# Part of the causal mask in spare contraction rows, and bias plus rest added ahead by GpSimd in the expert stage

## What was changed

In the attention, `qst` and `kst` grow from 75 to 128 rows. Rows 75 to 127 hold the mask's entries for 53 of the 128 places of a diagonal block, and both are loaded once at the start, as rows 64 to 127, of 16 x 256 columns each. The mask's own matmul therefore covers only the first 75 columns of each diagonal block. Where a matmul of 256 columns covered a diagonal block and another, it is now two of 128, since only the diagonal one may use the mask rows. Before each half of the heads is loaded, `SyncE` sets the three rows of the maximum in `qst` to zero.

In the expert stage GpSimd adds bias and rest of a tile (`rest`) two tiles ahead; VectorE adds that to the second matmul's output and writes `sum_out`; GpSimd stores it, taking the token numbers straight from `tile_in`. The buffers `tile_in`, `ztT` and `sum_out` go from 6 to 8, and the load of tile t + 8 waits until tile t is stored. The scatters of the two halves of a sequence get a semaphore each, so the second no longer waits for the first to land.

```diff
@@ -22,7 +22,7 @@
 ROW = 2 * D + 1
 NOBODY = 2 * NTOK
 MASKED = -1e38
-DEEP = 6
+DEEP = 8
 PLAN = 16
 SAVES = 3 * 16
@@ -114,8 +114,10 @@
         krot = two("krot", [P, T, D])
         part = two("part", [P, PARTS, 2 * S], bf16)
         res = two("res", [P, 2 * S])
-        qst = two("qst", [ROWS, H * S], bf16)
-        kst = two("kst", [ROWS, H * S], bf16)
+        qst = two("qst", [P, H * S], bf16)
+        kst = two("kst", [P, H * S], bf16)
         nmax = two("nmax", [P, HG, T])
         mres = two("mres", [P, HG * T])
         nmp = two("nmp", [P, P], bf16)
...
@@ -386,11 +374,14 @@
             def stack_qk(b, p, g):
+                if isinstance(b, int) and b == 0 and g == 0:
+                    sp.wait_ge(rest_loaded, 4 * 16)
                 if g == 0:
                     sp.wait_ge(qk_saved, SAVES * (b + 1))
                 else:
                     sp.wait_ge(exp_filled, past(12 * (b - 1)))
                 cols = slice(g * HG * S, (g + 1) * HG * S)
+                sp.dma_start(qst[p][STACK:ROWS, cols].bitcast(u32), dram["no_max"]).then_inc(qk_spread[g], 16)
                 for a in range(PARTS):
                     to = slice(PARTS * HD * a, PARTS * HD * (a + 1))
                     sp.dma_start(qst[p][to, cols], dram["q_parts"][p, a:a + PARTS].rearrange("i (d n) -> (i d) n", d=HD)[:, cols]
@@ -437,13 +428,14 @@
                 pad = sp.value_load(pad_u[0:1, e:e + 1], min_val=0, max_val=E * REGION - P)
                 sp.dma_start(zs[bass.ds(pad, P), :], pad_row[:, :]).then_inc(pad_stored, 16)
             sp.wait_ge(pad_stored, 16 * (E + 1))
-            sp.wait_ge(row_scattered, 2 * 16 * B)
+            for t in range(T):
+                sp.wait_ge(row_scattered[t], 16 * B)
             sp.wait_ge(plan_ready, PLAN)
             def load_tile(t, k, i):
                 row = sp.value_load(start_u[0:1, bass.ds(t, 1)], min_val=0, max_val=E * REGION)
                 if later(t, DEEP):
-                    sp.wait_ge(row_ready, t - DEEP + 1)
+                    sp.wait_ge(out_stored[k], 16 * i)
                 sp.dma_start(tile_in[k][:, :], zs[bass.ds(row, P), :]).then_inc(tile_loaded[k], 16)
             tile_steps(sp, load_tile)
...
@@ -522,13 +515,13 @@
             def scatter_waits(b, t):
                 pool.wait_ge(slot_ready, 5 * (b + 1))
                 pool.wait_ge(acc_ready, 2 * (b + 1))
-                if later(b, 1) or t:
-                    pool.wait_ge(row_scattered, 16 * (2 * b + t))
+                if later(b, 1):
+                    pool.wait_ge(row_scattered[t], 16 * b)
             def scatter(b, p, t):
                 pool.indirect_dma_start(dram["by_expert"], bass.IndirectOffsetOnAxis(slot_u[p][:, t:t + 1], 0),
-                                        rows[p][:, t, :], None).then_inc(row_scattered, 16)
+                                        rows[p][:, t, :], None).then_inc(row_scattered[t], 16)
             def step(s, r):
                 f, g_, o_, w = r % 2, (r + 1) % 2, r % 2, (r + 1) % 2
@@ -579,28 +572,33 @@
             tokens = pool.to_reg(NTOK - 1)
             by_token = out.rearrange("b s d -> (b s) d")
-            def store(k):
-                pool.indirect_dma_start(by_token, bass.IndirectOffsetOnAxis(out_row[k][:, 0:1], 0), sum_out[k][:, :],
-                                        None, bounds_check=tokens, oob_is_err=False).then_inc(out_stored[k], 16)
+            def store(t, k):
+                pool.indirect_dma_start(by_token, bass.IndirectOffsetOnAxis(tile_in[k][:, 2 * D:ROW].bitcast(u32), 0),
+                                        sum_out[k][:, :], None, bounds_check=tokens, oob_is_err=False
+                                        ).then_inc(out_stored[k], 16)
             def add_rest(t, k, i):
-                pool.wait_ge(y_ready, t + 1)
-                if later(t, DEEP):
-                    pool.wait_ge(out_stored[k], 16 * i)
-                tt(sum_out[k][:, :], y[k % 2][:, :], tile_in[k][:, D:2 * D], ALU.add).then_inc(sum_ready, 1)
-                if later(t, 1):
-                    pool.wait_ge(sum_ready, t)
-                    pool.wait_ge(row_ready, t)
-                tt(out_row[k][:, :], tile_in[k][:, 2 * D:ROW].bitcast(u32), none[:, :], ALU.add).then_inc(row_ready, 1)
-                if later(t, 1):
-                    store((k - 1) % DEEP)
-            tile_steps(pool, add_rest)
-            pool.wait_ge(row_ready, NT)
-            pool.wait_ge(sum_ready, NT)
-            store((NT - 1) % DEEP)
+                e = pool.value_load(expert_u[0:1, bass.ds(t, 1)], min_val=0, max_val=E - 1)
+                pool.wait_ge(tile_loaded[k], 16 * (i + 1))
+                if later(t, 2):
+                    pool.wait_ge(sum_ready, t - 1)
+                tt(rest[k % 4][:, :], tile_in[k][:, D:2 * D], b2b[:, bass.ds(e, 1), :].rearrange("p o d -> p (o d)"),
+                   ALU.add).then_inc(rest_ready, 1)
+            def turn_out(t, k, i):
+                if more(t, 2):
+                    add_rest(t + 2, (k + 2) % DEEP, i + (k + 2) // DEEP)
+                else:
+                    pool.wait_ge(sum_ready, t + 1)
+                store(t, k)
+            pool.wait_ge(plan_ready, PLAN)
+            add_rest(0, 0, 0)
+            add_rest(1, 1, 0)
+            tile_steps(pool, turn_out)
         @block.scalar
@@ -742,8 +740,8 @@
                           (taken, "region"), (token, "token"), (steps128, "steps128"), (tile_no, "tile_no"), (b1c, "b1c"),
                           (b2b, "b2b")):
                 act.dma_start(t_[tuple(slice(None) for _ in t_.shape)], dram[n]).then_inc(late_loaded, 16)
-            for t_ in kst:
-                act.dma_start(t_[STACK:ROWS, :].bitcast(u32), dram["ones_k"]).then_inc(late_loaded, 16)
+            for t_, n in ((kst[0], "kst_rest"), (qst[0], "qst_rest"), (kst[1], "kst_rest"), (qst[1], "qst_rest")):
+                act.dma_start(t_[P // 2:P, :].bitcast(u32), dram[n]).then_inc(rest_loaded, 16)
             act.wait_ge(lnb_filled, 1)
             copy(wkv[L:L + 1, :], m1[L:L + 1, 0:2 * D]).then_inc(bias_ready, 1)
             act.wait_ge(setup, 16)
@@ -1121,21 +1119,21 @@
                 if more(t):
                     fetch(t + 1, k + 1)
                 if later(t, 1):
-                    add_bias(t - 1, k + 1)
-            def add_bias(t, k):
-                e = dve.value_load(expert_u[0:1, bass.ds(t, 1)], min_val=0, max_val=E - 1)
+                    add_up(t - 1, (k - 1) % DEEP, i + (k - 1) // DEEP)
+            def add_up(t, k, i):
                 dve.wait_ge(down_filled, t + 1)
-                if later(t, 2):
-                    dve.wait_ge(sum_ready, t - 1)
-                dve.tensor_tensor(y[k % 2][:, :], ps_max[k % 2][:, 0:D], b2b[:, bass.ds(e, 1), :].rearrange("p o d -> p (o d)"),
-                                  ALU.add).then_inc(y_ready, 1)
+                dve.wait_ge(rest_ready, t + 1)
+                if later(t, DEEP):
+                    dve.wait_ge(out_stored[k % DEEP], 16 * i)
+                dve.tensor_tensor(sum_out[k % DEEP][:, :], ps_max[k % 2][:, 0:D], rest[k % 4][:, :],
+                                  ALU.add).then_inc(sum_ready, 1)
             dve.wait_ge(moe_loaded, 2 * 16)
             fetch(0, 0)
             tile_steps(dve, half_relu)
-            add_bias(NT - 1, NT - 1)
+            add_up(NT - 1, (NT - 1) % DEEP, (NT - 1) // DEEP)
         @block.tensor
@@ -1196,7 +1194,7 @@
             def max_chunk(b, p, g, c):
                 n = 12 * b + 6 * g + c
                 if c == 0:
-                    pe.wait_ge(qk_spread[g], 2 * PARTS * 16 * (b + 1))
+                    pe.wait_ge(qk_spread[g], (2 * PARTS + 1) * 16 * (b + 1))
                 pe.wait_ge(max_read, past(n - 1))
                 bank = ps_max[c % 2]
                 t, nh, h0 = (0, 4, 4 * c) if c < 2 else (1, 2, 2 * c - 4)
@@ -1204,9 +1202,13 @@
                 v = bank[:, :].rearrange("p (h k) -> p h k", h=nh)
                 for i in range(nh):
                     col = (g * HG + h0 + i) * S
-                    mm(bank[:, i * w:(i + 1) * w], qst[p][0:STACK, col + t * P:col + (t + 1) * P],
-                             kst[p][0:STACK, col:col + w], start=(i == 0), stop=False)
-                mm(v[:, :, t * P:(t + 1) * P], ident16[:, :], mask16[:, 0:1, :].broadcast_to((P, nh, P)),
+                    q = slice(col + t * P, col + (t + 1) * P)
+                    if t == 1:
+                        mm(bank[:, i * w:i * w + P], qst[p][0:STACK, q], kst[p][0:STACK, col:col + P],
+                           start=(i == 0), stop=False)
+                    mm(bank[:, i * w + t * P:(i + 1) * w], qst[p][:, q], kst[p][:, q],
+                       start=(i == 0 and t == 0), stop=False)
+                mm(v[:, :, t * P:t * P + ROWS], ident16[:, :], mask16[:, 0:1, 0:ROWS].broadcast_to((P, nh, ROWS)),
                    start=False).then_inc(max_filled, 1)
             def exp_chunk(b, p, g, c):
@@ -1220,9 +1222,12 @@
```

(36 more changed lines are left out.)

## What the kernel has to compute

```python
def attn(h, Wq, bq, Wk, bk, Wv, bv):              # landmark attention on layernorm(x)
    q, k, v = softmax(h @ Wq + bq), softmax(h @ Wk + bk), h @ Wv + bv
    kl = k.reshape(B, 64, S // 64, D).mean(2)
    mid = einsum('bkl,bld->bkd', einsum('bkd,bld->bkl', kl, k), k * v)
    return einsum('bqk,bkd->bqd', einsum('bqd,bkd->bqk', q, kl), mid)

def ffn(x):                                        # also on layernorm(x)
    h = rmsnorm(x)
    q = heads(h @ Wq.T); lat = layernorm(h @ Wdkv.T)
    k, v = heads(lat @ Wuk.T), heads(lat @ Wuv.T)  # 16 heads of 8
    q, k = rope(q), rope(k)
    s = where(causal, q @ k.T / sqrt(8), -inf)
    x = x + (softmax(s) @ v) @ Wo.T
    z = rmsnorm(x)
    top = argmax(z @ gate_w.T + gate_b)            # one of 4 experts for each token
    return x + relu(z @ W1[top].T + b1[top]) @ W2[top].T + b2[top]

xn = layernorm(x)                                  # x is (16, 256, 128), float32
return x + attn(xn) + ffn(xn)
```

## The kernel as it stood

| | |
|---|---|
| time, median of 3 runs | 537.98 us (537.49 to 540.71) |
| time of the profiled execution | 538.46 us |
| its span in the profile | 536.6 us |
| busy in the span: PE, DVE, ACT, POOL | 459.7, 367.2, 295.5, 289.3 us |
| busy in 60 to 412 us (352 us): PE, DVE, ACT, POOL | 336.15, 278.56, 214.05, 192.32 us; granted clock 0.99 |
| busy in 450 to 520 us (70 us): PE, DVE, ACT, POOL | 68.05, 41.94, 51.12, 50.11 us; granted clock 0.96 |
| first tile of the expert stage on PE; last store issued by POOL | 450.28 us; 528.55 us |

### Profiler output for the unedited kernel

How to read it: one execution, slowest core, us unless ns; L and a number is a source line. 1 busy time by engine, 2 the same in 40 slices (tenths; PEclk the granted TensorE clock), 3 DMA queues, 4 the chain that set the end, 5 groups by cost and what they waited for, 6 DMA issues and landing times.

```text
span 536.6 us, 13968 instructions
## 1 busy us (share of the span) xinstructions
PE 459.7 (86%) x4085; PEld 326.3 (61%) x4085; DVE 367.2 (68%) x1217; ACT 295.5 (55%) x802; POOL 289.3 (54%) x446
## 2 busy tenths in 40 slices
PE   0677899999999999889999999999898714999991
PEld 0345566675666667466666666666654414999981
DVE  4345758887887888768888778887776341666661
ACT  1233556576565656646656656666554412777760
POOL 4265444564757465445657574564602330678884
PEclk9997999999999999989999999999998955999996
DMA  5014523415243351505142442515230522232320
GB/s 160 0 45 95 128 77 75 121 32 140 61 112 90 73 127 44 141 24 139 39 124 75 97 105 68 126 42 124 75 86 11 179 73 66 74 95 89 91 81 17
DMA packets 42104, 45.86 MB, mean 85 GB/s; under 512 B 8679, under 2 KB 35372, under 8 KB 41778
## 3 DMA queue, kind: packets, MB, share of 16 engines
q1 hardware_dynamic: 36636, 37.32, 27.7%
q0 software_dynamic: 2656, 6.31, 3.4%
q10 hardware_dynamic: 2748, 1.43, 1.0%
HBM read 29.29 MB, written 15.55 MB: 84 GB/s over the span
## 4 chain that ended last, share of the span: by engine, by line
PE 56%; DVE 11%; issue 9%; ACT 7%; POOL 6%; DMA 6%; SPq 2%; DVEq 1%; POOLq 0%; ACTq 0%
PE m L1144 16%; PE ps_max L1144 12%; PE ps_exp L1144 10%; PE ps_pv L1144 9%; DMA by_expert<-rows,slot_u 3%; POOL out L585 3%; ACT eqk L665 2%; DVE nmax L865 2%; ACT eqk L664 2%; DVE x1b L900 1%; PE m L1300 1%; POOL sum_out L457 1%; PE m L1191 1%; DMA tile_in<-by_expert 1%; PE m L1172 1%
## 5 line engine op out<-in xcount | busy, mean ns | idle before, releaser
L865 DVE TENSOR_REDUCE nmax<-ps_max 128x2 f32<-128x512 f32 (+1 forms) x192 | 130.8, 688 | 61.2 <-PE ps_max L1144 58.6
L652 ACT ACTIVATE prob<-ps_exp 128x512 f32<-128x512 f32 x192 | 114.9, 599 | 79.5 <-PE ps_exp L1144 78.1
L1144 PE MATMUL ps_max<-kst,qst 72*128 72x256 bf16 (+1 forms) x512 | 75.4, 249 | 3.2 <-DMA kst<-k_parts 2.3
L1144 PE MATMUL ps_exp<-qst,kst 75*128 75x128 bf16 (+1 forms) x512 | 74.4, 247 | 0.2
L1144 PE MATMUL ps_pv<-prob,vals 128*32 128x128 f32 (+1 forms) x1024 | 68.4, 340 | 0.0
L1144 PE MATMUL ps_max<-mask,ident 128*128 128x256 bf16 (+1 forms) x192 | 60.6, 315 | 0.0
L1144 PE MATMUL ps_exp<-mask,ident 128*128 128x256 bf16 (+1 forms) x192 | 59.8, 311 | 0.0
L457 POOL TENSOR_TENSOR kh<-eqk,sk 128x256 f32<-128x256 f32 x16 | 9.8, 612 | 92.3 <-DVE sk L855 92.3
L1144 PEld LDWEIGHTS ps_exp<-qst,kst 75*128 75x128 bf16 x512 | 44.9, 99 | 12.2 <-issue 1.2
L530 POOL DMA_INDIRECT by_expert<-rows,slot_u x32 | 33.6, 1050 | 34.2 <-DVE slot_u L949 26.8
L1144 PEld LDWEIGHTS ps_max<-kst,qst 72*128 72x128 bf16 x512 | 42.8, 102 | 10.4 <-issue 3.6
(11 more groups left out here) (177 smaller groups left out, 1063.5 us busy)
## 6 DMA issues: line engine op xcount, KB each, us to landing
qst<-q_parts SPq DMA_DIRECT2D x96, 96.0 KB
kst<-k_parts SPq DMA_DIRECT2D x96, 96.0 KB
tile_in<-by_expert SPq DMA_DIRECT2D x35, 128.5 KB, 2.1
q_parts<-part SPq DMA_DIRECT2D x16, 192.0 KB
k_parts<-part SPq DMA_DIRECT2D x16, 192.0 KB
x_in<-in_x SPq DMA_DIRECT2D x16, 128.0 KB, 2.2
q_parts<-part SPq DMA_DIRECT2D x16, 128.0 KB
prob<-in_w SPq DMA_DIRECT2D x2, 1024.0 KB, 4.8
```

The source lines that it names most:

```text
L652: act.activation(dst, src, ACT.Exp).then_inc(exp_ready, 1)
L865: dve.tensor_reduce(dst, src, axis=AX.X, op=ALU.max, negate=True).then_inc(max_read, 1)
L1144: return pe.matmul(o_, lhsT, rhs, start=start, stop=stop)
```

## Forecast, written ahead of the run

The prediction took PE to bound the steady attention and POOL to set the expert stage's pace late. Its terms (attention, scatters, expert stage, start loads) summed as 538 - 16 - 2 - 3 + 1 = 518 us, range 507 to 530.

## On the chip

Change in run time: -2.5%.

The kernel after the change takes 525.57 us (median, 523.81 to 526.52) against 538.42 us: a ratio of 0.975 [0.972, 0.978]. A second pairing gave 526.34 us against 541.1 us, a ratio of 0.972 [0.969, 0.976]. The prediction was 518 us, 507 to 530.

The account below looks back on a forecast made before the run.

Parts of the forecast that it names:

- The expert term (3 us): Expert stage: POOL sets the pace, which hardly changes; only the hole after the sixth tile closes with eight buffers, saving 3 us.
- The attention term (16 us): Attention: fewer mask columns on PE save 23 us in all; waits and fixed order swallow part, leaving 16 us.
- The scatters (2 us): Change of stages: the last sequence's two scatters overlap without the wait between them, saving about 2 us.
- The loads at the start (1 us): Start of the kernel: the longer loads cost about 1 us, since the DMA engines are idle soon after.
- The strongest rival: Attention: 512 extra matmuls' weight loads don't hide, adding 51 us against 23, about 562 us; slower was given 0.04.

## Review

### Why the prediction was right, with two terms mis-sized

The change made the kernel 12.9 us faster where 20 us were forecast, with the time inside the range. That is in part luck: a term that was far too large and one that was too small partly cancelled, and the reading behind each fell short. TensorE was taken as the limit of the attention, where VectorE stood right behind it, and GpSimd as that of the expert stage, where VectorE set the pace.

- **The gain comes from two parts, the expert stage and the mask.** With the mask part undone, the rest of the change alone measured 0.986 [0.983, 0.989] of the time before, 7.9 us; the mask part alone 0.985 [0.982, 0.989], also 7.9 us. In the traces the expert stage is 7.7 to 8.1 us shorter where the clock returned equally late at its start, and the attention 3.9 to 5.8 us where one early step ran at the same clock. The forecast had 3 and 16 us. The two parts' 15.8 us lie above the 12.9 and 14.8 us of the whole change in its two measurements, but within the intervals.
- **In the expert stage VectorE set the pace before.** Its round for a tile held no wait for another engine and took 2.02 us, 0.7 us of it in two gaps at register loads; TensorE's was 1.89 us. GpSimd only followed: in the first 31 tiles its sum began 0.08 to 0.20 us after VectorE's add had ended, and where VectorE's adds came faster, at the end, its round of sum, copy of the row numbers and store took 1.79 us. The change takes a load from VectorE, and the tiles came 1.924 us apart instead of 2.048, about 3.6 us over 30 tiles. Putting the load alone back into the changed kernel returned 3 to 5 us by the timed runs and 2.5 us by the trace.
- **The other half of the stage's gain lies at its end.** From the 34th tile to the last store it took 12.5 us before and 8.2 us after. There GpSimd counts: before, its sums of the last tiles queued behind its stores, and from the start of VectorE's last add to the last store it took 3.83 us; with bias and rest added ahead it took 1.44 us. This is read from the traces and was not tried alone, nor were the eight buffers, with which a wait for a load before the last tile (0.93 us in one trace of the kernel before) is gone.
- **The expert term (3 us) failed at three steps.** It took GpSimd for the engine that sets the pace, and so held that the pace would hardly change, since an add stays on each engine. It read a hole from the chain of waits, where a tile's load stood with 4.00 us; on TensorE that hole, before the eleventh tile, was 1.0 us long, and the second trace of the kernel before doesn't have it. And it counted instructions without asking which of them still stand between a tile's second matmul and its store.
- **The attention term (16 us) failed at the step from TensorE's columns to time**, because VectorE was as near to being the limit. That TensorE pays by column, and that cutting 256 columns into two of 128 is nearly free, was right: four matmuls of 128 columns take 0.23 us where two of 256 took 0.22, and the mask's matmul fell from 0.22 to 0.13 us. Yet the steady step fell only from 23.5 to 23.3 us, and the attention by 3.3 and 4.1 us in two pairs of traces. The columns came back as waits: TensorE's listed waits for VectorE in twelve steps rose from under 1 us to 5.6 us. Three runs show that VectorE set the step after the change, and that the two engines had been limits side by side before. With VectorE's maxima taken over a quarter of the columns, and no other instruction changed, the step with the mask change was 22.35 us and without it 23.23 us, and the attention 12.2 us shorter with it. So the smaller mask alone gave 0.28 us a step (23.56 to 23.28), the lighter VectorE alone 0.33 us, and both together 1.21 us. With the mask's matmul cut on to 4 columns, another 1.9 us of columns a step, the step at full clock was still 22.9 to 23.0 us.
- **What misled was the busy share.** TensorE was busy 336 of 352 us before, which read as the limit. The slots of successive matmuls overlap and each holds its matmul's drain, so a wait shorter than a drain doesn't appear in it. In the changed kernel a matmul of 150 columns is shown 0.23 us long at 302.29 us, and the next begins at 303.12 us; the profile lists 0.60 us of idle time, though one of 300 columns had let the next start after 0.13 us. The Trainium skill warns on its page "Perfetto Trace Analysis", section "Identifying the Most-Contended Engine", that matmul busy share is no good measure of how near a kernel is to the limit, because matmuls are pipelined. This case agrees: TensorE was busy 336 of 352 us, and 1.45 us of columns taken out of a step gave about 0.25 us. What told more stood in the trace before the change: in a step of 23.56 us VectorE waited only three times, 2.8 us in all, and otherwise worked without a listed idle time and handed its results to a fixed order on TensorE.
- **The scatters (2 us) gave nothing.** The second scatter did go out 2.3 us earlier after the last slots (1.74 instead of 4.07 us after VectorE wrote them), but the writes of the pad rows then ended the wait (6.77 us on the chain), and from the last rank matmul to the first tile it took 13.18 us instead of 13.02, and 14.04 instead of 14.73 in the second pair of traces, no difference clear of that between two traces of one kernel.
- **The loads at the start (1 us) cost 0.4 and 0.1 us**, by the start of the first score matmul.
- **The strongest rival, weight loads of 128 rows that don't hide, did not occur**: matmuls of 128 columns, in groups of four, cost 55 to 60 ns each. The Trainium skill ("TensorE: Matmul & The Clock Gate", section "Back-to-back issue gap") gives about 81 ns for a stream of weight loads and matmuls of 128 columns. The measured groups lie below that, and the measurement decides.

One thing stays open in part. By the timed runs the mask part alone gave 7.9 us, by the traces 3.9 to 5.8 us in the attention. The executions that were traced (538.46 and 539.58 us before, 534.45 us with the mask part alone) lie only 4.0 and 5.1 us apart, where the medians are 540.87 and 532.94 us. Why executions of one kernel differ by that much is not shown.

### What to carry to other kernels

Before pricing a saving by an engine's busy share, follow a steady step around: if other engines work without a gap between two hand-overs to it, only what lies between the hand-overs that it does itself can shrink. A busy share of TensorE near one is no proof that it is the limit; compare the starts of successive matmuls with their column counts. Where two engines' rounds are equally long, see which one begins right after the other ends: that one follows, and the other has the round to shorten. There, look for small scalar work (a register load); on the path from the last late operand to the end, look for adds that can be done ahead.

### What the runs showed of the hardware that was not expected

Shorter work on TensorE can be followed by a lower clock on it. With the mask's matmul cut to 4 columns, waits of 0.76, 0.28 and 0.61 us for VectorE were followed by 3 us at the 1.2 GHz level, and such steps took 24.1 to 24.3 us instead of 23.0. In the changed kernel itself, a wait of 0.88 us for VectorE at 61 us (after 0.48 us at 59 us) was followed by the same fall of the clock, and that step took 22.73 us at 0.86, where the kernel with the mask part alone, with the same two waits, took 20.84 us at 1.00. With the mask part undone, the clock of the same step fell to 0.87 (23.60 us) after waits of 0.54 and 0.81 us, and it ran at full clock (21.40 us) in two traces of the kernel before with 0.54 to 0.59 and 0.81 us. So the listed waits alone do not decide whether the clock falls.

At the loop's turn TensorE waits for "issue", 3.7 and 4.1 us in two traces before and 5.1 and 6.0 us after, where it executes 4597 matmuls instead of 4085. That longer wait is part of what the attention didn't gain; what makes it longer was not tried.
